# A mixture of experts whose turned rows move by 32 bytes in SBUF

## What was changed

The area "route" begins at 140072. `over_old` rounds it up to a multiple of 32, so `xeT_hi` lies at 140096. With the change the area begins at 140128, which leaves 32 by 64. All that lies in it moves by 32 bytes: `xeT`, `xeTC`, `gate` and `mid`. The area "x", with `mid2`, stays.

```diff
@@ -965,7 +965,7 @@
             step_i = sb(st, "step_i", [P, E], I32)
 
 
-            spot = {"x": x_at, "route": route_at}
+            spot = {"x": x_at, "route": -(-(route_at + 32) // 64) * 64 - 32}
 
             def over_old(where, name, shape, dt):
                 n = 4
```

## The computation

```python
pre = jnp.einsum('ech,edh->ecd', expert_inputs, ff_pre_act_weight)
gate = jnp.einsum('ech,edh->ecd', expert_inputs, gate_weight)
expert_out = jnp.einsum('ecd,ehd->ech', pre * jax.nn.silu(gate), ff_post_act_weight)
...
x = _layernorm(x + _L0_attn_ref(x, L0_attn_Wq, L0_attn_Wk, L0_attn_Wv), axis=-1)
x = _layernorm(x + _L0_ffn_ref(x, ...), axis=-1)
```

## Baseline

| | before |
|---|---|
| median of three runs | 1796.47 us (1795.34 to 1797.11) |
| profiled execution, its own time | 1795.19 us |
| its span in the trace | 1793.4 us |
| TensorE busy | 1655.7 us (92%) |
| ScalarE busy | 1288.2 us (72%) |
| VectorE busy | 1158.8 us (65%) |
| GpSimd busy | 303.3 us (17%) |
| L1271 on the chain that ended last | 22% of the span |
| L1286 on that chain | 10% of the span |
| up matmuls of 512 columns | 3 x 512, mean 397 to 399 ns |
| short up matmuls (xeTC), 128x256 | 3 x 96, mean 279 to 280 ns |

### Its profile

One profiled execution on the slowest core, in us unless ns is written; L12 is line 12 of the kernel. 1 busy time (PEld: TensorE's weight loads), 2 busy tenths in 40 slices (PEclk: granted clock), 3 DMA queues, 4 the chain that ended last, 5 costly groups with the idle time before them and its releaser, 6 DMA issues. The chain is left out here.

```text
span 1793.4 us, 31580 instructions
## 1 busy us (share of the span) xinstructions
PE 1655.7 (92%) x10818; PEld 1007.6 (56%) x10818; DVE 1158.8 (65%) x2181; ACT 1288.2 (72%) x1485; POOL 303.3 (17%) x295
## 2 busy tenths in 40 slices
PE   8989999999999999999999976499999999999996
PEld 6733333333333333333333333488988998889985
DVE  7858686868686867677777766635454454545475
ACT  8889999999999999999999975323343242433424
POOL 2000000000000000000000010134424425344244
PEclk9989999999999999999999998799999999999998
DMA  5740101000100001010101006023222314323143
GB/s 192 233 165 22 31 23 30 24 27 26 27 27 26 27 23 30 21 33 18 36 18 35 18 24 229 16 61 69 61 64 58 105 15 110 70 56 105 13 129 117
DMA packets 74775, 108.19 MB, mean 60 GB/s; under 512 B 10811, under 2 KB 59748, under 8 KB 74705
## 3 DMA queue, kind: packets, MB, share of 16 engines
q1 hardware_dynamic: 59792, 89.36, 15.6%
q0 software_dynamic: 14880, 17.82, 5.6%
q10 hardware_dynamic: 32, 0.07, 0.0%
HBM read 75.77 MB, written 35.91 MB: 62 GB/s over the span
## 5 line engine op out<-in xcount | busy, mean ns | idle before, releaser
L761 ACT ACTIVATE probs<-scores 128x1536 f32<-128x1536 f32 (+1 forms) x384 | 520.6, 1379 | 21.6 <-PE scores L688 16.3
L802 DVE TENSOR_REDUCE sums<-expq 128x1 f32<-128x1408 f32 (+6 forms) x448 | 347.6, 829 | 12.8 <-ACT expq L767 12.8
L688 PE MATMUL scores<-aq,ak 98*128 98x512 bf16 (+3 forms) x1280 | 303.6, 352 | 42.0 <-ACT probs L761 19.6
L704 PE MATMUL o_ps<-probs,vh 128*32 128x512 f32 (+3 forms) x2560 | 339.1, 542 | 0.0
L1457 ACT ACTIVATE gate<-up_ps 128x512 f32<-128x512 f32 x128 | 76.6, 599 | 331.8 <-PE up_ps L1271 331.6
L688 PE MATMUL scores<-ak,aq 98*128 98x512 bf16 (+3 forms) x1184 | 263.9, 342 | 17.0 <-ACT probs L761 9.0
L767 ACT ACTIVATE expq<-scores 128x1536 f32<-128x1536 f32 x192 | 274.7, 1448 | 2.0
L688 PEld LDWEIGHTS scores<-ak,aq 98*128 98x128 bf16 x1184 | 91.0, 98 | 238.3 <-ACT expq L767 94.6
L789 DVE TENSOR_TENSOR hidden<-probs,after 128x384 f32<-128x384 f32 x128 | 71.0, 555 | 235.8 <-ACT probs L761 235.8
L688 PEld LDWEIGHTS scores<-aq,ak 98*128 98x128 bf16 x1280 | 96.6, 98 | 214.9 <-ACT probs L761 73.2
L1271 PE MATMUL up_ps<-xeT_hi,wup_hi 128*128 128x512 f32 x512 | 204.5, 399 | 4.1 <-issue 2.6
(11 more groups left out here) (254 smaller groups left out, 2582.0 us busy)
## 6 DMA issues: line engine op xcount, KB each, us to landing
raw<-w_T SPq DMA_DIRECT2D x16, 1024.0 KB, 7.1
split_dram<-parts SPq DMA_DIRECT2D x48, 256.0 KB, 3.0
aq<-split_dram SPq DMA_DIRECT2D x192, 64.0 KB
raw<-wg_T SPq DMA_DIRECT2D x8, 1024.0 KB, 5.0
ak<-split_dram SPq DMA_DIRECT2D x32, 192.0 KB
xT<-x_T SPq DMA_DIRECT2D x8, 512.0 KB, 4.6
ak<-split_dram SPq DMA_DIRECT2D x32, 128.0 KB
x_sb<-x_tok SPq DMA_DIRECT2D x1, 4096.0 KB, 15.6
```

The source lines that it names most:

```text
L688: last = nc.tensor.matmul(dst[:, at:at + w], still, moving[0:KS, lo:lo + w], start=True, stop=True, skip_group_check=True)
L704: last = nc.tensor.matmul(dst[32 * r:32 * r + 32, BLK - w:BLK], vh[j % 2][:, k, :], probs[:, m % P_RING, at:at + w], start=first, stop=Tru ...
L761: last = nc.scalar.activation(probs[:, m % P_RING, 0:w], src[:, 0:w], ACT.Exp, scale=HD ** -0.5)
L802: last = nc.vector.tensor_reduce(sums[:, j % 2, col:col + 1], expq[:, n % X_RING, at:at + w], AX.X, ALU.add)
```

## A guess before measuring

The prediction took TensorE to bound the eight experts, where the change acts. Its terms summed as 1796.5 - 10.4 (long up products) + 1.0 (short ones) = 1787.1 us, with a range of 1784 to 1799 us.

## On the chip

New time over old: 0.9977, so close to no change.

The changed kernel takes 1792.07 us (median of 10 runs, 1790.53 to 1793.58), the kernel before 1796.04 us in the same comparison: 4.0 us less, a ratio of 0.9977, 95% interval 0.9969 to 0.9985. The span of the profiled execution went from 1793.4 to 1790.6 us. Instructions and their order are the same on every engine.

What follows compares the result with a forecast made beforehand.

Steps and rivals of the forecast that it cites:

- TensorE bounds the experts: In the eight experts TensorE sets the time; the start-to-start step counts, 233.5 ns for 512 columns, not the modelled 399 ns.
- The 1536 long up products: Up matmuls of 512 columns in the experts: a common remainder by 64 saves 6.8 ns each, 10.4 us.
- The short up products: The 288 up matmuls of 256 columns in the experts: like remainders cost 3.5 ns each, 1.0 us.
- Everything else: Down products, attention and routing keep their addresses; gate and mid move, but VectorE and ScalarE have slack: no change.
- The weak point named: Projections' speed may come from weights at 0 or quieter neighbourhood: no change, 1796.5 us; within 0.2% had chance 0.33.
- The strongest way to a slower kernel: Up products: like remainders add 7 ns per 512 columns, 3.5 ns per short one: 1808.3 us; slower by over 0.2%: 0.17.

## Afterwards

### Why the prediction was right in its direction and wrong in its size

The main cause of the measured 4.0 us is the distance of the two operands of the up products: the byte address of the turned rows, which move through TensorE, less that of the up weights, which are stationary. What this distance leaves by 256 sets the step of the matmuls, and the change took it from 32 to 64. That made the 1536 long up matmuls, which follow each other without a gap on the path that sets the end, step by 229.8 ns in the mean in place of 233.3 ns, 5.4 us. TensorE alone, with no other engine at work, steps by 233.3 ns at a distance of 32 and by 228.9 ns at 64. With the up weights moved by 32 bytes and the rows by 64, which leaves the rows at their old remainder by 64 and gives a distance of 64 too, the up products stepped by 228.9 ns and the whole kernel took 1793.4 against 1796.8 us.

- **TensorE bounds the experts, and the step from start to start is the price.** Right: TensorE was busy for 518.9 of the 520 us from 1180 to 1700 us, and the sum of the changed steps, -4.7 us, is what the expert stage became shorter by in the traces.
- **The 1536 long up products save 6.8 ns each, 10.4 us.** This is the step that failed. They saved 3.5 ns each, 5.4 us. The 226.7 ns were taken from the projections, where both operands leave 0 by 64, on the condition that a common remainder by 64 is what makes them faster. That condition was wrong: what the projections had was a distance of 0 by 256. The change only brought a distance of 64, whose level is 228.9 ns, and even that not everywhere: 288 matmuls stayed at 233.3 ns. With the rows moved by 224 bytes, to a distance of 0, all 24 stretches of them stepped by 226.7 ns and the whole kernel took 1788.4 us, near the 1787.1 us forecast for the change.
- **The short up products lose 3.5 ns each, 1.0 us.** Right in direction, too large: 1.1 ns, 0.3 us, for the same reason; 120.0 ns belongs to distance 0.
- **Everything else keeps its addresses and so its time.** Not quite: the down products kept their addresses, but have two levels, 113.3 and 117.8 ns, and one stretch fewer fell on the lower one, 0.4 us. Moving `gate` and `mid` did nothing: with them put back to a remainder of 0 the kernel took 1792.1 us.
- **The weak point named, that the projections may owe their speed to the weights at 0 or to a quieter neighbourhood.** Neither held: with the weights at 0 and the rows at 32 by 64 the long up products stepped by 233.3 ns as before, and TensorE alone shows the same levels. That only one pair of remainders had been seen was the real weakness.
- **The strongest way to a slower kernel, like remainders adding 7 ns.** Not seen at 512 columns: like remainders at distance 0 are the fastest case of all. A slower kernel lies elsewhere: 1799.9 against 1796.8 us where the down products had a distance of 128 and the up products one of 96.

### What to carry to other kernels

Where TensorE streams without gaps, compare the step from start to start of equal matmuls in different stages, and write the distance between moving and stationary operand by 256 bytes beside it. In FP32R with 512 moving columns distance 0 was best (226.7 ns against up to 233.3, 2.9%). With 256 columns it was among the slowest (120.0 ns), so the two want different places. There the lowest step, 113.3 ns, came at 64 and 192 only, but could not be counted on: the level was 117.8 ns in other bursts, and in all short up products of the changed kernel at distance 64, where the kernel before had 116.7 ns at distance 32. A pad that moves one operand moves all that is declared behind it: with pads ahead of the up weights and behind them, the 3.0 us lost in the down products ate nearly half of the 6.7 us that the long up products won.

### What the runs showed of the hardware that was not expected

- The step of an FP32R matmul depends on the distance of its operands by 256 bytes: 226.7, 228.9, 232.1 to 233.3, or 233.3 ns for 512 columns, and 113.3 to 120.0 ns for 256, at full granted clock and with no other engine at work.
- A stream locks into a level and keeps it over 96 matmuls. On the level of 228.9 ns the single steps repeat in threes, mostly 226, 229 and 232 ns.
- At one and the same distance two levels are possible, 228.9 and 233.3 ns in the long up products, 113.3 and 117.8 ns in the down products; so a change elsewhere can shift the time of untouched matmuls, here by 0.4 us, and by 1.7 us where the turned rows lay at a distance of 128.
- Half of a good repeat can be worse than a smaller shift: a distance of 128 (232.3 ns in the kernel) is nearly as slow as 32 (233.3 ns), while 64 is faster (228.9 ns).
